# POOL normalises three of the four tiles of the third layer norm, with new orders on all engines

## What was changed

POOL gets a step `pool_norm`, the same subtraction and multiplication that `norm` makes on VectorE, and makes it for tiles 0, 1 and 2 of the third layer norm, after the three powers; tile 3's stays on VectorE. The orders of all four engines are new, from the front layer on, and most PSUM banks with them. A ScalarE form of `k_split` is added that no order uses. The diff below leaves out the parts of the orders between those shown.

```diff
--- before.py
+++ after.py
...
 PE_ORDER = """
...
-    scores.1.0/01 scores.2.0/23 scores.3.0/45 q_spread.1/7 v.2/0 q_spread.2/1 scores.0.0/23 scores.5.0/45 scores.4.0/67 mq.1/0
-    k.2/2 turn.ln2.3/1 mq.0/3 scores.7.0/45 logits.1.0/01 mq.2/3 scores.6.0/67 q.3/2 scores.9.0/45 logits.0.0/01 k.3/3 mq.3/2
-    scores.8.0/67 logits.2.1/01 v.3/3 logits.2.0/45 scores.8.1/01 scores.9.1/23 scores.10.1/67 logits.3.1/01 scores.11.1/23
...
+    q_spread.1/7 scores.0.0/01 scores.1.0/23 scores.2.0/45 v.1/6 q.2/0 mq.0/1 scores.3.0/23 scores.7.0/45 turn.ln2.3/0 k.2/7
+    logits.0.0/23 scores.6.0/01 k.3/7 q.3/6 scores.5.0/23 scores.4.0/45 q_spread.2/7 mq.3/0 v.3/1 scores.8.0/45 mq.1/7
+    logits.3.1/01 scores.9.0/23 mq.2/7 v.0/6 logits.1.0/45 scores.8.1/01 scores.9.1/67 scores.10.1/23 logits.2.1/01
...
-    mix.7.3/4 mix.7.1/4 mix.7.0/4 mix.7.6/4 mix.7.7/4 turn.ln3.0/5 turn.ln3.1/2 turn.ln3.2/3 oturn.3/0 gate.back.0/4 up.back.0/5
-    turn.inner.3/3 proj.3/0 up.back.2/1 gate.back.2/2 up.back.1/4 gate.back.1/0 down.back.0.0/3 turn.ln3.3/2 down.back.2.0/5
-    gate_up.back.3.0/2 gate_up.back.3.2/0 gate_up.back.3.1/1 down.back.1.0/3 down.back.3.0/4 down.back.3.2/4 down.back.3.1/4
...
+    logits.7.2/01 logits.7.3/45 logits.7.1/23 mix.7.0/6 mix.6.4/6 mix.6.6/6 mix.6.3/6 mix.6.2/6 mix.7.5/6 mix.7.4/6 mix.6.1/6
+    mix.7.3/6 mix.6.5/6 mix.7.1/6 mix.7.2/6 mix.7.7/6 mix.7.6/6 turn.ln3.0/7 oturn.3/4 turn.ln3.1/6 gate.back.0/5 turn.inner.3/7
+    proj.3/4 turn.ln3.2/7 up.back.0/2 gate.back.1/6 up.back.1/3 gate.back.2/4 up.back.2/7 turn.ln3.3/2 down.back.0.0/5
+    gate_up.back.3.0/4 gate_up.back.3.1/2 gate_up.back.3.2/6 down.back.2.0/7 down.back.1.0/3 down.back.3.0/4 down.back.3.2/4
+    down.back.3.1/4
 """
 SCALAR_ORDER = """
-    high.ln1.0 high.ln1.1 gate_weights.0 up_weights.0 high.ln1.2 silu.front.1 silu.front.0 down_weights.0 silu.front.2
...
-    o_copy.3 high.ln3.0 high.ln3.1 high.ln3.2 tanh.back.0 turned.inner.3 tanh.back.2 tanh.back.1 high.ln3.3 tanh.back.3.0
-    tanh.back.3.2 tanh.back.3.1
+    high.ln1.1 gate_weights.0 high.ln1.0 up_weights.0 high.ln1.2 silu.front.1 silu.front.0 down_weights.0 silu.front.2
...
+    exp.7.3 o_copy.3 high.ln3.0 high.ln3.1 tanh.back.0 turned.inner.3 high.ln3.2 tanh.back.1 tanh.back.2 high.ln3.3
+    tanh.back.3.0 tanh.back.3.2 tanh.back.3.1
...
 VECTOR_ORDER = """
...
-    rmax.15.0 recip.2 m_all.7 attend.2 wo_centred.0 stats.inner.2 stats.inner.0 aggr.inner.0 x_att.1 x_att.0 stats.ln3.1
-    aggr.inner.2 x_att.2 stats.ln3.0 stats.ln3.2 aggr.ln3.2 aggr.ln3.0 aggr.ln3.1 norm.ln3.0 norm.ln3.1 norm.ln3.2 low.ln3.0
-    recip.3 low.ln3.2 attend.3 stats.inner.3 aggr.inner.3 low.ln3.1 gated.back.0 x_att.3 stats.ln3.3 aggr.ln3.3 hmul.back.0.0
-    gated.back.2 norm.ln3.3 hmul.back.2.0 gated.back.1 low.ln3.3 hmul.back.1.0 residual.back.0 gated.back.3.0 gated.back.3.2
...
+    stats.inner.0 rmax.14.1 m_all.7 recip.2 attend.2 stats.inner.2 aggr.inner.0 wo_centred.0 aggr.inner.2 x_att.0 x_att.2
+    x_att.1 stats.ln3.0 stats.ln3.2 aggr.ln3.2 stats.ln3.1 aggr.ln3.1 aggr.ln3.0 low.ln3.0 recip.3 attend.3 stats.inner.3
+    aggr.inner.3 gated.back.0 low.ln3.1 x_att.3 stats.ln3.3 aggr.ln3.3 low.ln3.2 hmul.back.0.0 norm.ln3.3 gated.back.1
+    gated.back.2 low.ln3.3 hmul.back.2.0 hmul.back.1.0 gated.back.3.0 residual.back.0 hmul.back.3.0 gated.back.3.2
...
 POOL_ORDER = """
-    spread.1 spread.0 masks.0 masks.2 power.ln1.0 power.ln1.1 masks.4 power.ln1.2 ident16.0 power.ln1.3 m_zero.0 masks.3 masks.1
-    masks.5 pair.0 k_weights.0 power.ln2.1 power.ln2.0 v_weights.0 power.ln2.2 q_split.1 q_rest.1 k_split.1 k_diag.0 k_rest.1
-    power.ln2.3 q_split.2 q_rest.2 k_diag.1 k_split.2 carry.1 k_rest.2 k_diag.2 q_split.3 carry.0 k_split.3 k_rest.3 carry.2
-    k_diag.3 carry.3 q_rest.3 power.inner.1 power.inner.0 power.inner.2 power.ln3.0 power.ln3.2 power.ln3.1 power.inner.3
-    power.ln3.3
+    ident16.0 masks.2 spread.0 masks.4 power.ln1.1 power.ln1.0 spread.1 power.ln1.2 power.ln1.3 masks.0 masks.5 m_zero.0
+    k_weights.0 pair.0 masks.1 v_weights.0 power.ln2.1 power.ln2.0 power.ln2.2 masks.3 q_split.1 q_rest.1 k_diag.0 k_split.1
+    k_rest.1 power.ln2.3 k_diag.1 carry.3 q_split.2 q_rest.2 k_split.2 k_split.3 k_rest.2 k_rest.3 carry.1 k_diag.2 q_split.3
+    q_rest.3 k_diag.3 carry.0 carry.2 power.inner.1 power.inner.0 power.inner.2 power.ln3.2 power.ln3.1 power.ln3.0
+    pool_norm.ln3.0 pool_norm.ln3.2 pool_norm.ln3.1 power.inner.3 power.ln3.3
 """
 
 
@@ -130,6 +131,10 @@
 
 SPLIT = {(f, i) for f in ("front", "back") for i in range(TILES) if ("hmul", f, i, CHUNKS - 1) in NTH}
 ON_POOL = {i for i in range(TILES) if ("k_split", i) in NTH}
+
+
+def norm_of(name, i):
+    return ("pool_norm" if ("pool_norm", name, i) in NTH else "norm", name, i)
 
 
 def rest_of(kind, i):
@@ -153,6 +158,8 @@
     if kind == "down":
         return (FREED_BY[kind],) + rest[:2]
     if kind in ("q", "k"):
+        if kind == "k" and ("k_split", rest[0]) in SCALAR:
+            return ("k_split", rest[0])
         return (f"{kind}_high",) + rest if rest[0] in ON_POOL else rest_of(kind, rest[0])
     if kind == "mix":
         return ("o_copy", rest[0] // 2)
@@ -340,7 +347,7 @@
                     pe.wait_ge(*after("attend", i))
                     rows = attended[:, i, :]
                 else:
-                    pe.wait_ge(*after("norm", name, i))
+                    pe.wait_ge(*after(*norm_of(name, i)))
                     rows = ln[name]["xn"][:, i, :]
                 return nc.tensor.transpose(begin("turn", name, i)[:, 0:P], rows, ident[:, :])
 
@@ -563,6 +570,10 @@
                 act.wait_ge(*after("k", i))
                 return copy(k_full[:, i, :] if i in ON_POOL else k_half[:, i, :], bank("k", i)[:, 0:P])
 
+            def k_split(i):
+                act.wait_ge(*after("k", i))
+                return activate(k_less[:, i, :], bank("k", i)[:, 0:P], ACT.Copy, scale=par("low_slot"))
+
             def v_copy(i):
                 act.wait_ge(*after("v", i))
                 return copy(v_diag[:, 2 * i:2 * i + 2, :, :].rearrange("p u a e -> p (u a e)"), bank("v", i)[:, 0:P])
@@ -585,7 +596,7 @@
                 return copy(mixed[:, i, :, :].rearrange("p x (t q) -> p x t q", q=KB), mix_sums(i).rearrange("p (t x q) -> p x t q", x=2, q=KB))
 
             run = dict(gate_weights=gate_weights, up_weights=up_weights, down_weights=down_weights, q_weights=q_weights, bo_all=bo_all_, high=high_,
-                       turned=turned_, silu=silu, tanh=tanh, q_high=q_high, spread_copy=spread_copy, k_high=k_high, v_copy=v_copy, m_rows=m_rows,
+                       turned=turned_, silu=silu, tanh=tanh, q_high=q_high, spread_copy=spread_copy, k_high=k_high, k_split=k_split, v_copy=v_copy, m_rows=m_rows,
                        exp=exp, o_copy=o_copy)
             for kind, *which in SCALAR:
                 if kind in ("exp_table", "silu_table"):
@@ -802,6 +813,7 @@
                 return g_.tensor_scalar(k_less[:, i, :], k_full[:, i, :], par("low_slot"), None, ALU.mult)
 
             def k_rest(i):
+                pool.wait_ge(*after("k_high", i))
                 pool.wait_ge(*after("k_split", i))
                 return g_.tensor_tensor(k_rows[:, PER_TILE * i:PER_TILE * (i + 1), :].rearrange("p u c -> p (u c)"), k_full[:, i, :], k_less[:, i, :],
                                         ALU.subtract)
@@ -810,6 +822,12 @@
                 pool.wait_ge(*after("aggr", name, i))
                 pool.wait_ge(half_set, 1)
                 return g_.tensor_tensor(ln[name]["rstd"][:, i:i + 1], ln[name]["mv"][:, i, 1:2], neg_half[:, :], ALU.pow)
+
+            def pool_norm(name, i):
+                L = ln[name]
+                pool.wait_ge(*after("power", name, i))
+                return g_.tensor_scalar(L["xn"][:, i, :], source[name](i), L["mv"][:, i, 0:1], L["rstd"][:, i:i + 1],
+                                        ALU.subtract, ALU.mult)
 
             def spread_(n):
 
@@ -836,7 +854,7 @@
                 return g_.tensor_tensor(x_mid[:, i, :], x_front[:, i, :], bo_all[:, :], ALU.add)
 
             run = dict(ident16=ident16_, masks=masks_, pair=pair, k_weights=k_weights, v_weights=v_weights, q_split=q_split, q_rest=q_rest, k_split=k_split,
-                       k_rest=k_rest, spread=spread_, k_diag=k_diag_, power=power, carry=carry, m_zero=m_zero)
+                       k_rest=k_rest, spread=spread_, k_diag=k_diag_, power=power, carry=carry, m_zero=m_zero, pool_norm=pool_norm)
             for kind, *which in POOL:
                 run[kind](*which).then_inc(done[kind], 1)
 
```

More of the change, by code:

```diff
@@ L50 @@
     warm.25/7 warm.26/7 warm.27/7 warm.28/7 warm.29/7 warm.30/7 warm.31/7 warm.32/7 warm.33/7 warm.34/7 warm.35/7 warm.36/7
-    turn.ln1.0/6 turn.ln1.1/0 warm.37/7 warm.38/7 warm.39/7 warm.40/7 warm.41/7 warm.42/7 warm.43/7 warm.44/7 gate.front.1/1
-    turn.ln1.2/0 gate.front.0/2 up.front.1/6 up.front.0/3 gate.front.2/1 up.front.2/0 down.front.1.0/2 down.front.0.0/3
```

(63 more changed lines are left out.)

## The computation

```python
x = x + 0.5 * ffn(layernorm(x))      # "front" layer, first layer norm (ln1)
x = x + attention(layernorm(x))      # second layer norm (ln2), and one inside (inner)
x = x + 0.5 * ffn(layernorm(x))      # "back" layer, third layer norm (ln3)

def layernorm(x):                    # over the last axis, 128 wide
    return (x - mean(x)) / sqrt(var(x) + 1e-5)

def ffn(x):                          # 128 -> 384 -> 128, integer weights times 1/127
    return (silu(x @ wg.T) * (x @ wu.T)) @ wd.T

def attention(x):                    # causal, 512 tokens, 16 query heads of 8 on 4 key heads
    q, k, v = x @ Wq + bq, x @ Wk + bk, x @ Wv + bv
    out = softmax(mask(q @ k.T / sqrt(8))) @ v
    return (layernorm(out) * ln_g + ln_b) @ Wo + bo
```

## Baseline

| | us |
|---|---|
| median of 3 runs | 60.41 (60.24 to 60.56) |
| profiled execution, its own time | 60.8 |
| its span, slowest core | 59.0 (cores 58.2 to 59.0) |

### Profiler output for the unedited kernel

The page is one execution under the profiler, slowest core; times in us unless marked ns, Lnnn a source line. Parts: engine busy times, 40 slices in busy tenths (PEclk is TensorE's granted clock), DMA queues, the critical chain, the costliest instruction groups (busy, mean ns, idle before and its releaser), DMA issues.

```text
span 59.0 us, 2251 instructions; the slowest of 8 cores (58.2 to 59.0 us)
## 1 busy us (share of the span) xinstructions
PE 53.0 (90%) x827; PEld 40.5 (69%) x827; DVE 46.2 (78%) x135; ACT 38.2 (65%) x83; POOL 22.8 (39%) x57
## 2 busy tenths in 40 slices
PE   1999659999999999999999999999999997989920
PEld 1997559989967756556765576577768946969810
DVE  3377549999958999999689999999546549898930
ACT  1604196328699788889969985589999754343200
POOL 1995990175997089791000000200333602220000
PEclk9999999999999999999999999999999999999999
DMA  0759800000000000000000000000000000000122
GB/s 0 172 69 264 221 16 0 11 0 6 0 0 17 0 0 6 0 0 11 0 0 0 11 0 0 0 0 11 0 0 0 11 0 0 0 0 11 50 72 62
DMA packets 2219, 1.50 MB, mean 26 GB/s; under 512 B 496, under 2 KB 2208, under 8 KB 2208
## 3 DMA queue, kind: packets, MB, share of 16 engines
q1 hardware_dynamic: 2064, 1.29, 9.0%
q10 hardware_dynamic: 144, 0.07, 0.4%
HBM read 1.09 MB, written 0.26 MB: 23 GB/s over the span
## 4 chain that ended last, share of the span: by engine, by line
PE 40%; issue 38%; POOL 9%; DVE 5%; ACT 2%; POOLq 0%; DVEq 0%
PE banks L313 38%; POOL inner_rstd L812 4%; POOL ln_rstd L812 2%; PE banks L345 2%; DVE back_hu L677 2%; POOL k_diag L829 1%; POOL k_less L802 1%; ACT probs L581 1%; POOL x_mid L836 1%; ACT wg_s L516 1%; POOL q_parts L798 1%; DVE x_att L727 1%; DVE ln_xn L654 1%; DVE triples L644 1%; DVE y L682 0%
## 5 line engine op out<-in xcount | busy, mean ns | idle before, releaser
L581 ACT ACTIVATE probs<-banks 128x1024 f32<-128x1024 f32 (+1 forms) x20 | 18.1, 951 | 2.9 <-PE banks L313 2.8
L702 DVE TENSOR_REDUCE m_part<-banks 128x4 f16<-128x1024 f32 (+7 forms) x16 | 15.2, 986 | 0.8 <-PE banks L313 0.6
L313 PE MATMUL banks<-probs,v_diag 128*32 128x128 f32 x288 | 9.6, 276 | 0.0
L812 POOL TENSOR_TENSOR inner_rstd<-inner_mv,neg_half 128x1 f32<-128x1 f32 x4 | 2.2, 555 | 18.5 <-DVE inner_mv L649 18.5
L812 POOL TENSOR_TENSOR ln_rstd<-ln_mv,neg_half 128x1 f32<-128x1 f32 x12 | 6.5, 554 | 6.7 <-DVE ln_mv L649 6.5
L313 PEld LDWEIGHTS banks<-probs,v_diag 128*32 128x32 f32 x288 | 7.3, 109 | 1.9 <-issue 1.4
L313 PE MATMUL banks<-k_diag,q_rows 64*128 64x512 f16 (+7 forms) x48 | 7.5, 318 | 0.2
L313 PE MATMUL banks<-q_shifted,k_diag 64*128 64x256 f16 x72 | 7.0, 272 | 0.0
L702 DVE TENSOR_REDUCE m_stat<-banks 128x4 f16<-128x256 f32 (+7 forms) x8 | 5.5, 750 | 0.9 <-PE banks L313 0.9
L313 PE MATMUL banks<-warm_zeros 128*128 128x128 f16 x45 | 4.3, 281 | 1.2 <-DVE warm_zeros L599 1.2
L313 PEld LDWEIGHTS banks<-warm_zeros 128*128 128x128 f16 x45 | 4.2, 134 | 1.3 <-DVE warm_zeros L599 1.2
(11 more groups left out here) (117 smaller groups left out, 121.7 us busy)
## 6 DMA issues: line engine op xcount, KB each, us to landing
out<-y SPq DMA_DIRECT2D x4, 64.0 KB, 1.7
wg_i<-wg SPq DMA_DIRECT2D x1, 192.0 KB, 3.8
wu_i<-wu SPq DMA_DIRECT2D x1, 192.0 KB, 5.2
wd_i<-wd SPq DMA_DIRECT2D x1, 192.0 KB, 5.3
x_rows<-x SPq DMA_DIRECT2D x1, 128.0 KB, 3.4
bias_f<-bias SPq DMA_DIRECT2D x1, 72.0 KB, 4.2
x_rows<-x ACTq DMA_DIRECT2D x1, 64.0 KB, 2.3
x_rows<-x SPq DMA_DIRECT2D x1, 64.0 KB, 2.1
```

The lines of the kernel that those rows point to most:

```text
L313: return mm(ps, w, x, start=start, stop=True, skip_group_check=True)
L581: return activate(probs[w][:, e, :, 0:n, :].rearrange("p a n c -> p a (n c)"), banks("logits", w, e)[:, :, 0:2 * ROWS * n], ACT.Exp)
L702: return v.tensor_reduce(o, banks("scores", t, c)[:, :, 0:WIDE * (z - a)].rearrange("p a (u b k) -> p a b u k", b=IN_PAIR, k=KB), AX.XY, A ...
L812: return g_.tensor_tensor(ln[name]["rstd"][:, i:i + 1], ln[name]["mv"][:, i, 1:2], neg_half[:, :], ALU.pow)
```

## Expected

TensorE was taken to bound the kernel nearly everywhere, with VectorE waiting for POOL around the moved normalisations. From 60.41 us, 0.3 was taken off (front, up to 0.27; tail no change), giving 60.1 us, range 59.4 to 61.0.

## Measured

Change in run time: +3.9%.

| | before | changed |
|---|---|---|
| median, us | 60.48 | 62.97 (62.64 to 63.4) |
| ratio, 95% interval | | 1.0391 (1.0351 to 1.0431) |
| profiled execution, its own time, us | 60.8 | 62.7 |
| span, slowest core, us | 59.0 | 60.9 |

A forecast was written before the change was run, and what follows sets the result against it.

The forecast's parts named there:

- the tail: End of the kernel: no change; one more VectorE subtraction after the last tile's residual, which is reached about as much earlier.
- the prediction's first step: Third layer norm: taking three normalises off VectorE removes work from an engine that was waiting for POOL.
- A normalise was put at 0.61 us: Third layer norm on POOL: each moved normalise 0.61 us, after POOL's tensor-scalar over 128x128 at 609 ns.
- the normalises were to end near 47.8 us: Third layer norm on POOL: end near 47.8 us, against 48.6 us if left at the old start.
- a 0.76 us wait: VectorE's wait before the last attention residual; should go, as tile 2's inner norm is aggregated before the residuals.
- The front's 0.27 us: Front: gate weights converted behind one cast instead of two; the 0.27 us cast leaves the chain, up to 0.27 us gained.
- The rival: Attention: POOL's tile 3 key split and rest delay tile 2's key diagonal; TensorE stands 1.0 us, 61.1 us; slower 0.28.
- the new order of the attention: Attention: the new order moves work both ways; no gain or loss entered in the sum.

## Looking back

### Why the prediction was wrong

The forecast was 60.1 us, faster by 0.3 us, within 59.4 to 61.0; the kernel took 62.97 us beside 60.48.

**The main cause is the landing of the last store, which the sum left out.** The step that failed is the tail, put at no change: it counted VectorE's work after the last tile's residual and not what the last store waits for. While the kernel runs, blocks of instructions come in by DMA, four of them 8 KB long, and the last of these moves with the number of VectorE's instructions. Before, it came 0.35 us after the first store was issued, ahead of the other three. With three normalises fewer in VectorE's stream it comes into the last store: a sixteenth of that store's packets begin only when the load's packet has ended, and from issue to landing the store takes 2.84 us instead of 1.67 (means of eight cores). That is 1.2 us, half of what was lost.

Taking three unrelated memsets away from VectorE in the kernel before, with every normalise left where it was, cost as much alone (62.14 us beside 60.77, last store 2.80 us); and 16 idle memsets added to the changed kernel brought the store back to 1.67 us and the ratio from 1.039 to 1.021. In the kernel before with only the normalises moved to POOL, three idle memsets on VectorE did the same (2.88 to 1.68 us). So the prediction's first step failed as well, that VectorE's operations cost nothing while it waits: on its own engine they cost nothing, but their number counted. The traces show where in the stream the load comes. Waits included, VectorE has 188 instructions in the three kernels with the late load, and it came when 187 of them had begun, on every core; with 191, in three kernels, when 181 or 182 had. Why the load's packet takes 0.38 to 1.55 us there, where it took 0.31 to 0.53 before, is not shown.

The Trainium skill, "Runtime: NRT & Kernel Launch", section "Instruction fetch mechanics", says that the sequencer drives its own DMA queue to fetch the next page and calls the cost of crossing a block "mostly hidden". The trace agrees in that the instruction loads stand on queues apart from the data's, though the loads that move with VectorE's stream and the one that moves with POOL's share a queue number (q14). It does not agree with the cost where a block's load meets the last store: 1.2 us there. The page's blocks are of 16 KiB; the trace has such blocks on the queue with seven loads (q8) and blocks of 8 KB on the one that matters here.

**The normalise on POOL cost another 0.2 us.** The prediction saw that POOL was the engine waited for and that more work there was dear. Two terms were mis-sized. A normalise was put at 0.61 us, after the nearest tensor-scalar; it took 0.78 to 0.79 us, 2.35 us for three. And the normalises were to end near 47.8 us because an earlier aggregate would spare a 0.76 us wait; they ended at 49.04, since the attention residual then waited 0.56 us for TensorE, and the powers began no earlier (44.89 us against 44.78, means of eight cores). So the second turn came 1.23 us after the first, after a wait for POOL. With the normalises back on VectorE, the new orders and VectorE's count kept, it came 0.84 us after the first, the stretch from the first power to the last store's issue shrank from 12.48 to 12.25 us, and the median of four runs fell from 62.07 to 61.62 us. Of these 0.45 us the trace puts 0.23 down to the normalise. In the old orders, where three turns stand in a row on TensorE, the same move without the late load cost 1.26 us of that stretch and 1.5 us of time (62.29 beside 60.77).

**The front's 0.27 us gained nothing.** The prediction took a cast of 0.27 us out of the waits ahead of the conversion of the gate weights. In the chains of the two kernels the conversion started at 5.70 us instead of 5.71. That cast is one of two things that it waits for; the other is the landing of the weights. As a mean of eight cores it started at 5.76 us instead of 6.00, but at 6.08 and 6.07 in the two kernels that have the same front order and memsets added, where on 15 of 16 cores it began within 0.03 us of the landing. And what was gained was gone by the first power of the third layer norm: from the conversion to there the three kernels with the new orders took 38.96 to 39.17 us, the five with the old 38.73 to 38.99. A chain shows the last of several waits, and taking it out leaves the next.

**The rival did not happen.** The way to slower that was named was a wait of TensorE for the key diagonal of tile 2. On the slowest cores that diagonal came at 22.67 us instead of 22.38, that of tile 3 at 23.98 instead of 25.36, and the waits of TensorE have no entry for either. That the kernel came out slower had other reasons.

**What the new orders cost besides, and what stays open.** The prediction let the new order of the attention pass as work moved both ways and put it at nothing. With the normalises on VectorE and the load out of the way, the new orders are still 1.1% (0.6 to 1.5%) slower than the old. From the first power to the last store's issue this kernel takes 12.25 us where the kernel before takes 11.73, and all of the 0.52 us lies ahead of the first turn, which starts 2.86 us after the first power instead of 2.29 (means). The normalises were done 0.9 us before that turn, and TensorE was busy with the attention's last sums, 112 matmuls of them in a row where there were 88; first the kernel before, then this one:

```profile
44.89 2.65 PE L313 MATMUL banks<-probs,v_diag 128*32 128x128 f32 x88
```

```profile
45.19 3.26 PE L321 MATMUL banks<-probs,v_diag 128*32 128x128 f32 x112
```

In the changed kernel the row is as long (3.26 us) and the first turn as late (2.87 us). The trace shows this place; no run put the old order of the sums back alone. The parts add up to 1.17 (landing) + 0.23 (normalise on POOL) + 0.52 (sums) = 1.9 us, as much as the two profiled executions differ (62.7 and 60.8 us). The ratio of all runs gives 2.4 us; what makes the other 0.5 us is not shown.

### What to carry to other kernels

Look at what the last store waits for, and at what else moves on the DMA engines in the last microseconds, instruction loads among them: adding or removing a few instructions of one engine can move a load into the last transfer, and here that cost more than the change itself. So compare two versions of a kernel with that landing wait in view, and restore the count of instructions with idle ones before judging a change by its time. Measure a stage from its own first step, as the starts of two executions differ: from the first power to the last store's issue, three kernels that share this stage agreed to 0.01 us, while the first power itself moved by 0.4 us. Moving work off a waiting engine gained nothing here, as the receiver was the engine that is waited for.
